# Low parts of the last weights at other places on VectorE, two of them taken from GpSimd, and one rectification ahead of the expert choice

## The chip, the cores and the metric

The kernel runs on one core of a Trainium2 chip. Five engines work side by side from queues of their own and meet at semaphores: TensorE (PE in the rows; its weight loads are PEld), VectorE (DVE), ScalarE (ACT), GpSimd (POOL) and SyncE (SP), which issues the transfers. The metric is the device time of one execution, in microseconds.

## The reference, cut to what matters

Two decoder layers act on x, 4 batches of 256 positions with 256 features. The change lies in the last three steps of the second layer:

```python
x = x + _L1_attn_ref(_layernorm(x), ...)     # its last step: einsum('bno,fo->bnf', gate * out, w_out)
x = x + _L1_xattn_ref(ctx_512, _layernorm(x), L1_xattn_W, L1_xattn_b)
...
def _L1_ffn_ref(x, Wg, W0a, b0a, W0b, b0b, W1a, b1a, W1b, b1b):
    scores = softmax(einsum('bsh,eh->bse', x, Wg)); top_expert = argmax(scores)
    h0 = gelu(einsum('bsh,fh->bsf', x, W0a) + b0a);  out0 = einsum('bsf,hf->bsh', h0, W0b) + b0b
    h1 = relu(einsum('bsh,fh->bsf', x, W1a) + b1a);  out1 = einsum('bsf,hf->bsh', h1, W1b) + b1b
    mask0 = (top_expert == 0)
    return out0 * mask0 + out1 * (1 - mask0)
x = x + _L1_ffn_ref(_layernorm(x), ...)
```

Both experts are computed for every position, and one of the two results is chosen.

## The kernel before, in words

Each engine's program is written out by hand, instruction by instruction, with explicit waits on semaphores; no scheduler or planner orders anything, so an engine's queue is the order of the code. An instruction that waits holds up all that is behind it on its engine.

In the last stretch, batch follows batch. A product of high precision is made of three fast ones: each operand is split into a high part (a rounded copy) and a low part (the original minus the high part), and `product3` multiplies high by high, low by high and high by low. The high parts are copies on ScalarE; the low parts are subtractions with two inputs in SBUF, on VectorE or on GpSimd.

- **Output projection of the attention** (`project_heads`, `project_batch`): batches 0 and 1 are multiplied at full precision, batches 2 and 3 by `product3`, two halves t of a batch after each other, 48 products of 256 columns each. It needs the low parts of the output weights, `wol`, in four quarters: `weights_low(q)`, one subtraction of 128x1024 each, writes over the quarter of `wo` that batch 1's products have just used, so it waits until these are through (`wo_used`, for the last quarter `y1_ready`). Batch 3 also waits for the low parts of the heads (`heads_low(3, ...)`).
- **Norms** (`second_norms(n)` on VectorE): add the projection of batch n to x (`add_linear`), statistics, normalise, add the neighbour product (`add_pair`), statistics again, normalise again into `xn`. The reciprocal root between statistics and normalise is a small operation on GpSimd, `root`. TensorE turns `xn` (`transpose_norm`), ScalarE copies it out as `xh`, and VectorE makes `xl` (`low_part`).
- **Experts**: `up(b)` on TensorE writes the hidden layer of both experts to PSUM, 24 `product3` products each. ScalarE makes expert 0's hidden layer (`f0`, gelu), VectorE expert 1's (`relu_hidden(b)`, tile `hidden`), ScalarE the high parts `fh`, VectorE the low part of expert 0 (`gelu_low`), GpSimd that of expert 1 (`relu_low`, for batch 3 VectorE). `up(b)`'s second half for batch b waits until `relu_hidden(b - 1)` has emptied its banks. `down_experts(b)` multiplies by the second weights; it needs `fbh`, `fbl` (the low parts of those weights, one per expert, 128x1024 each), `gelu_low(b)`, `relu_low(b)` for its second half, and for b of 2 and more that `combine(b - 2)` is through.
- **Choice and sum**: `choose(b)` computes two scores per position on VectorE (four products with a sum, tile `junk`, and two small operations); `combine(b)` picks and adds to x, from where SyncE stores it.

The lines that the steps below name: 728 to 737 statistics and normalise, 1013 `heads_low`, 1028 `add_linear`, 1047 `relu_hidden`, 1056 to 1058 `combine`, 1066 to 1071 `choose`, 1076 and 1081 `gelu_low`, 1092 `weights_low` on VectorE; 521 `root`, 701 `split_down`, 706 `relu_low` on GpSimd; 1415 to 1417 `product3` on TensorE.

Of the kernel before, what the change touches and what calls it, by code (L numbers as in the profile page):

```python
# [16 lines left out]
F32 = mybir.dt.float32  # L17
# [47 lines left out]
def decoder(nc, a, sorted_in, sorted_out, out):  # L65
    ctx = ExitStack()
    with ctx:
# [161 lines left out]
        fb = sb("fb", [P, 2, FB, E])  # L229
# [6 lines left out]
        fbh = sb("fbh", [P, 2, FB, E], F32R)  # L236
# [18 lines left out]
        fbl = (fbl0, sb("fbl1", [P, FB, E], F32R))  # L255
# [237 lines left out]
        def _(pool):  # L493
# [72 lines left out]
            for n in range(STEPS + TAIL):  # L566
                b, h = divmod(n, H0)
# [128 lines left out]
            pool.tensor_tensor(rms[:], ms[:], rhalf[:], ALU.pow).then_inc(rms_ready, 1)  # L696
            split_up(1)

            def split_down(i):
                pool.wait_ge(late_high, 5)  # L700
                pool.tensor_tensor(fbl[i][:], fb[:, i], fbh[:, i].bitcast(F32), ALU.subtract).then_inc(fa_split, 1)

            def relu_low(b):
                pool.wait_ge(fh_ready, 2 * b + 2)
                wait_past(pool, f_ready, 2 * b - 2)
# [1 line left out]
                    .then_inc(fl1_ready, 1)  # L707

            for b in range(B):
                if b == 2:  # L710
                    split_down(0)
                    split_down(1)
                root(4 * B + 2 * b, b % 2)
                if b == B - 1:
                    relu_low(0)
                root(4 * B + 2 * b + 1, b % 2)
# [5 lines left out]
        def _(dve):  # L722
            ln = Chain(dve, ln_step)

            def norm_stats(link, src, slot, n_sem=var_ready):

                for t in range(TB):
                    last = dve.bn_stats(stats[:, slot, t, :], src[t])  # L728
                link(last)
                for t in range(TB):  # L730
                    last = dve.bn_aggr(mv[:, slot, t, :], stats[:, slot, t, :])
                link(last)
                dve.tensor_scalar(ve[:, slot, :], mv[:, slot, :, 1], EPS, None, ALU.add).then_inc(var_ready, 1)
# [7 lines left out]
            def tiles(buf, b):  # L741
                return [buf[:, TB * b + t, :] for t in range(TB)]
# [109 lines left out]
            for n in range(STEPS + TAIL):  # L852
                b, h = divmod(n, H0)
# [179 lines left out]
            def add_pair(b):  # L1033

                dve.wait_ge(rstd_ready, 4 * B + 2 * b + 1)
                l45(normalise(tiles(xn, b), tiles(x, b), b % 2))
                xb = x[:, TB * b:TB * b + TB, :]
                l45(dve.scalar_tensor_tensor(xb, xn[:, TB * b:TB * b + TB, :], 1.0 - 0.6, xb, ALU.mult, ALU.add))
                dve.wait_ge(pair_out, TB * b + TB)
                l45(dve.scalar_tensor_tensor(xb, pair[:, TB * b:TB * b + TB, :], 0.6, xb, ALU.mult, ALU.add))  # L1040
# [19 lines left out]
            def choose(b):  # L1060

                dve.wait_ge(xn_ready, TB * (3 * B + b + 1))
                dve.wait_ge(fg_in, 16)
                for t in range(TB * b, TB * b + TB):
                    for e in range(2):
                        last = dve.tensor_tensor_reduce(junk[:], xn[:, t, :], fgrow[:, e, :], 1.0, 0.0, ALU.mult, ALU.add,
                                                        lg2[:, t, e:e + 1])
                        ch(last)
                tb = slice(TB * b, TB * b + TB)
                ch(dve.tensor_tensor(choice[:, tb, 0:1], lg2[:, tb, 0:1], lg2[:, tb, 1:2], ALU.is_ge))  # L1070
                ch(dve.tensor_scalar(choice[:, tb, 1:2], choice[:, tb, 0:1], -1.0, 1.0, ALU.mult, ALU.add))
# [13 lines left out]
            def weights_low(q):  # L1085

                if q < 3:
                    dve.wait_ge(wo_used, q + 1)
                else:
                    dve.wait_ge(y1_ready, 2)  # L1090
                part = slice(q * H1 // 4, (q + 1) * H1 // 4)
                dve.tensor_tensor(wol[:, part, :], wo[:, part, :], woh[:, part, :].bitcast(F32), ALU.subtract).then_inc(late_low, 1)

            def second_norms(n):

                add_linear(n)
                norm_stats(l45, tiles(x, n), n % 2)
                if n == 0:
                    weights_low(0)
                if n == B - 1:  # L1100
                    low_part(3 * B + n - 1, n - 1)
                    gelu_low(0)
                add_pair(n)
                norm_stats(l45, tiles(x, n), n % 2)
                if n == 0:
                    weights_low(1)
                if n == 1:
                    low_part(3 * B, 0)
                dve.wait_ge(rstd_ready, 4 * B + 2 * n + 2)
                normalise(tiles(xn, n), tiles(x, n), n % 2).then_inc(xn_ready, TB)  # L1110

            second_norms(0)
            for q in (2, 3):
                weights_low(q)
            second_norms(1)
            dve.wait_ge(late_high, 6)
            heads_low(3, 0)
            heads_low(3, 1)
            choose(0)
            dve.wait_ge(facol_in, 32)  # L1120
            second_norms(2)
            low_part(3 * B + 1, 1)
            relu_hidden(0)
            second_norms(3)
            relu_hidden(1)
            gelu_low(1)
            low_part(3 * B + 3, 3)
            choose(1)
            choose(2)
            combine(0)  # L1130
            choose(3)
            relu_hidden(2)
            gelu_low(2)
            combine(1)
            relu_hidden(3)
            gelu_low(3)
# [824 lines left out]
```

## Time and profile before

| what | us |
| --- | --- |
| median of 3 runs | 704.28 |
| lowest and highest | 704.27, 709.03 |
| the profiled execution: its own time | 706.36 |
| the profiled execution: span from first to last instruction | 704.6 |
| TensorE busy in the span | 653.5 (93%) |
| VectorE busy | 316.5 (45%) |
| ScalarE busy | 288.3 (41%) |
| GpSimd busy | 256.5 (36%) |

The times of the rows below count from the span's start. The profiled execution's own time holds 1.8 us that lie around the span. Mean granted TensorE clock over the span: 0.979.

### The profile page before, as it was taken

The numbers are of one execution on the slowest core, as the hardware profiler recorded it, in microseconds if no ns is written. First come the engines' busy times: TensorE is split into PE (matmuls) and PEld (weight loads), VectorE is DVE, ScalarE is ACT, GpSimd is POOL, SyncE is SP. The second block draws the span as 40 slices with busy tenths as digits, with TensorE's granted clock in tenths as the row PEclk, the third lists the DMA queues.
The fourth block names the chain that finished last, engine by engine and source line by source line (L and its number), as shares of the span: only waits on it lengthen the run. The fifth ranks groups of instructions, "written<-read, shape, count | busy, mean of one in ns | idle before, by whom it ended". The sixth has DMA issues, their size and how long they took to land.

```text
span 704.6 us, 10898 instructions
## 1 busy us (share of the span) xinstructions
PE 653.5 (93%) x3838; PEld 536.0 (76%) x3838; DVE 316.5 (45%) x929; ACT 288.3 (41%) x627; POOL 256.5 (36%) x269
## 2 busy tenths in 40 slices
PE   7979889897879999888999999999999999988987
PEld 5966667574646666586888888888888888888987
DVE  5989989854312111171212121212121221389897
ACT  6478978853312222254333333333333333520431
POOL 6138755511400000256557434344444412322220
PEclk9999999999799999999999999999999999999998
DMA  8350000005920111115101010110100005000001
GB/s 269 123 173 2 2 1 1 1 1 192 367 98 30 46 46 45 46 47 180 37 23 39 29 53 23 36 37 22 37 22 0 0 1 165 1 0 1 2 16 45
DMA packets 25049, 39.80 MB, mean 56 GB/s; under 512 B 3184, under 2 KB 17712, under 8 KB 24880
## 3 DMA queue, kind: packets, MB, share of 16 engines
q1 hardware_dynamic: 24240, 37.17, 16.1%
q0 software_dynamic: 768, 2.10, 0.9%
q8 instruction: 24, 0.39, 0.2%
q14 instruction: 17, 0.14, 0.1%
HBM read 33.23 MB, written 6.03 MB: 56 GB/s over the span
## 4 chain that ended last, share of the span: by engine, by line
PE 64%; DVE 17%; ACT 6%; issue 5%; POOL 4%; DMA 2%; SPq 0%; DVEq 0%; POOLq 0%; ACTq 0%
PE banks L1415 11%; PE banks L1417 10%; PE banks L1416 10%; PE banks L1642 8%; PE banks L1747 4%; PE banks L1736 4%; PE banks L1658 4%; PE banks L1805 2%; PE banks L1737 2%; PE banks L1748 2%; DVE xn L737 2%; DVE stats L728 2%; DVE work L763 1%; PE banks L1513 1%; ACT pr L1230 1%
## 5 line engine op out<-in xcount | busy, mean ns | idle before, releaser
L982 DVE TENSOR_TENSOR masked<-banks,decay 128x768 f32<-128x768 f32 x32 | 30.6, 957 | 154.0 <-PE banks L1737 154.0
L655 POOL TENSOR_TENSOR square_sum<-square_sum,squares 128x512 f32<-128x512 f32 x32 | 41.2, 1287 | 131.6 <-ACT squares L1333 131.6
L1415 PE MATMUL banks<-xh,wh 128*128 128x512 f32 x192 | 78.6, 410 | 1.4 <-DVE xl L747 1.4
L1417 PE MATMUL banks<-xh,wl 128*128 128x512 f32 x192 | 75.8, 395 | 0.0
L1416 PE MATMUL banks<-xl,wh 128*128 128x512 f32 x192 | 75.7, 394 | 0.0
L1642 PE MATMUL banks<-gu,xgT 128*128 x120 | 55.9, 610 | 1.8 <-ACT xgT L1267 1.8
L577 POOL TENSOR_TENSOR qm<-qT,headmask 128x256 f32<-128x256 f32 x64 | 38.6, 619 | 36.7 <-PE banks L1506 33.1
L989 DVE SCALAR_TENSOR_TENSOR heads<-gd,banks 128x512 f32 (+1 forms) x32 | 22.0, 687 | 63.8 <-PE banks L1748 63.8
L1333 ACT ACTIVATE squares<-banks 128x512 f32<-128x512 f32 x32 | 19.2, 599 | 64.4 <-DVE heads L989 64.4
L1513 PE MATMUL banks<-ident,pr 128*128 128x128 f32 x192 | 33.0, 282 | 12.1 <-ACT prT L1237 11.3
L1513 PEld LDWEIGHTS banks<-ident,pr 128*128 128x128 f32 x192 | 22.9, 143 | 26.3 <-ACT pr L1230 21.0
L1417 PEld LDWEIGHTS banks<-xh,wl 128*128 128x128 f32 x192 | 36.1, 188 | 8.8
L1642 PEld LDWEIGHTS banks<-gu,xgT 128*128 128x128 f32 x120 | 23.2, 196 | 25.7 <-issue 25.1
L1415 PEld LDWEIGHTS banks<-xh,wh 128*128 128x128 f32 x192 | 36.1, 188 | 8.5 <-DVE xl L747 1.6
L1416 PEld LDWEIGHTS banks<-xl,wh 128*128 128x128 f32 x192 | 36.1, 188 | 6.9
L1506 PE MATMUL banks<-kT,qm 128*128 128x256 f32 x128 | 38.8, 385 | 0.0
L1415 PE MATMUL banks<-vh,xh 128*128 128x256 f32 x128 | 37.2, 291 | 1.1 <-ACT vd L1327 1.1
L1747 PE MATMUL banks<-masked,vd 128*128 128x256 f32 x128 | 38.2, 380 | 0.0
L1736 PE MATMUL banks<-qd,kd 128*128 128x256 f32 x128 | 38.2, 380 | 0.0
L931 DVE TENSOR_TENSOR rh<-banks,rgate 128x512 f32<-128x512 f32 x15 | 10.4, 692 | 59.6 <-PE banks L1651 36.8
L606 POOL IOTA distance<- 128x256 f32 x1 | 0.3, 350 | 100.6 <-PE banks L1658 100.6
L1272 ACT ACTIVATE rgate<-banks 128x512 f32<-128x512 f32 x15 | 9.0, 598 | 66.5 <-PE banks L1642 66.5
(279 smaller groups left out, 1810.8 us busy)
## 6 DMA issues: line engine op xcount, KB each, us to landing
gu<-in_gu SPq DMA_DIRECT2D x8, 1024.0 KB, 9.1
head_raw<-in_heads SPq DMA_DIRECT2D x16, 384.0 KB, 3.0
dn<-in_dn SPq DMA_DIRECT2D x8, 512.0 KB, 10.1
v_raw<-in_vpairs SPq DMA_DIRECT2D x8, 256.0 KB, 2.7
wo<-in_wo SPq DMA_DIRECT2D x1, 2048.0 KB, 7.8
sorted_in<-zero_row SPq DMA_DIRECT2D x15, 128.0 KB, 3.8
xg<-sorted_in SPq DMA_DIRECT2D x15, 128.0 KB, 2.2
sorted_out<-yb SPq DMA_DIRECT2D x15, 128.0 KB, 1.7
```

The source lines that it names most:

```text
L577: pool.tensor_tensor(qm[:, n % QM, :], qT[:, h // HB, ds(b * S, S)], headmask[:, TURN[h % HB]:TURN[h % HB] + 1].broadcast_to([P, S]), ALU. ...
L655: pool.tensor_tensor(square_sum[:, half], square_sum[:, half], squares[:, half], ALU.add)\
L982: dve.tensor_tensor(masked[:, p], banks[:, 4:6, 0:S + P], decay[:, ds(h, 1), :].broadcast_to([P, TB, S + P]), ALU.mult).then_inc(masked_re ...
L1415: pe.matmul(dst, lh, rh, start=first, stop=False)
L1416: pe.matmul(dst, lh, rl, start=False, stop=False)
L1417: return pe.matmul(dst, ll, rh, start=False, stop=last)
L1506: pe.matmul(bank[:, P:3 * P], qm[:, n % QM, P:2 * P], kT[:, h // HB, ds(b * S, S)], start=True, stop=True).then_inc(s_ready, 1)
L1513: last = pe.transpose(ps[2 + n % 2][:, i * P:(i + 1) * P], pr[:, n % PR, i * P:(i + 1) * P], ident[:])
L1642: last = pe.matmul(ps[1 + 4 * (j % 2) + bank][:], xgT[:, j % 2, k, :], gu[:, ds(e, 1), k, bank * FI:(bank + 1) * FI], start=(k == 0), stop ...
L1658: last = pe.matmul(ps[4][:, 0:E], rhT[:, j % 2, m, :], dn[:, ds(e, 1), m, :], start=(m == 0), stop=(m == FB - 1))
L1736: pe.matmul(ps[4 + j][:, 0:S], kd[:, i, c0:c0 + P], qd[:, i, c0:c0 + S], start=True, stop=True)
L1747: pe.matmul(ps[6 + p][:, j * S:(j + 1) * S], vd[:, t, i * D1:(i + 1) * D1], masked[:, p, j, 0:S], start=True, stop=False)
```

## The change

`weights_low(1)` moves up directly behind `weights_low(0)`; `weights_low(2)` and `weights_low(3)`, which stood between the norms of batch 0 and batch 1, move into the norms of batch 0. The two subtractions that make `fbl` leave GpSimd (`split_down`, ahead of the roots of batch 2) and become `down_low(0)` and `down_low(1)` on VectorE, between `choose(0)` and the norms of batch 3. `choose(0)` moves behind the norms of batch 2, `low_part` and `relu_hidden(0)`. Near the end `relu_hidden(2)` moves ahead of `choose(2)`, and `gelu_low(2)` ahead of `choose(3)`. No operation is added or removed in all.

```diff
--- before.py
+++ after.py
@@ -696,10 +696,6 @@
             pool.tensor_tensor(rms[:], ms[:], rhalf[:], ALU.pow).then_inc(rms_ready, 1)
             split_up(1)
 
-            def split_down(i):
-                pool.wait_ge(late_high, 5)
-                pool.tensor_tensor(fbl[i][:], fb[:, i], fbh[:, i].bitcast(F32), ALU.subtract).then_inc(fa_split, 1)
-
             def relu_low(b):
                 pool.wait_ge(fh_ready, 2 * b + 2)
                 wait_past(pool, f_ready, 2 * b - 2)
@@ -707,9 +703,6 @@
                     .then_inc(fl1_ready, 1)
 
             for b in range(B):
-                if b == 2:
-                    split_down(0)
-                    split_down(1)
                 root(4 * B + 2 * b, b % 2)
                 if b == B - 1:
                     relu_low(0)
@@ -1097,40 +1090,48 @@
                 norm_stats(l45, tiles(x, n), n % 2)
                 if n == 0:
                     weights_low(0)
+                    weights_low(1)
                 if n == B - 1:
                     low_part(3 * B + n - 1, n - 1)
                     gelu_low(0)
                 add_pair(n)
+                if n == 0:
+                    weights_low(2)
                 norm_stats(l45, tiles(x, n), n % 2)
                 if n == 0:
-                    weights_low(1)
+                    weights_low(3)
                 if n == 1:
                     low_part(3 * B, 0)
                 dve.wait_ge(rstd_ready, 4 * B + 2 * n + 2)
                 normalise(tiles(xn, n), tiles(x, n), n % 2).then_inc(xn_ready, TB)
 
+            def down_low(i):
+                dve.wait_ge(late_high, 5)
+                dve.wait_ge(fa_split, 2 + i)
+                dve.tensor_tensor(fbl[i][:], fb[:, i], fbh[:, i].bitcast(F32), ALU.subtract).then_inc(fa_split, 1)
+
             second_norms(0)
-            for q in (2, 3):
-                weights_low(q)
             second_norms(1)
             dve.wait_ge(late_high, 6)
             heads_low(3, 0)
             heads_low(3, 1)
-            choose(0)
             dve.wait_ge(facol_in, 32)
             second_norms(2)
             low_part(3 * B + 1, 1)
             relu_hidden(0)
+            choose(0)
+            down_low(0)
+            down_low(1)
             second_norms(3)
             relu_hidden(1)
             gelu_low(1)
             low_part(3 * B + 3, 3)
             choose(1)
+            relu_hidden(2)
             choose(2)
             combine(0)
+            gelu_low(2)
             choose(3)
-            relu_hidden(2)
-            gelu_low(2)
             combine(1)
             relu_hidden(3)
             gelu_low(3)
```

On VectorE, from the low part of the first quarter of the output weights (`wol`) to the first operation of batch 1's norms (`x<-banks,rms,x`). Before:

```order
L1092 TENSOR_TENSOR wol<-wo,woh 128x1024
L737 TENSOR_SCALAR xn<-x,mv,rstd 128x256 x2
L1038 SCALAR_TENSOR_TENSOR x<-xn,x 128x512
L1040 SCALAR_TENSOR_TENSOR x<-pair,x 128x512
L728 BN_STATS stats<-x 128x6 x2
L731 BN_AGGR mv<-stats 128x2 x2
L733 TENSOR_SCALAR ve<-mv 128x2
L1092 TENSOR_TENSOR wol<-wo,woh 128x1024
L737 TENSOR_SCALAR xn<-x,mv,rstd 128x256 x2
L1092 TENSOR_TENSOR wol<-wo,woh 128x1024 x2
L1028 SCALAR_TENSOR_TENSOR x<-banks,rms,x 128x256 x2
```

Now:

```order
L1085 TENSOR_TENSOR wol<-wo,woh 128x1024 x2
L730 TENSOR_SCALAR xn<-x,mv,rstd 128x256 x2
L1031 SCALAR_TENSOR_TENSOR x<-xn,x 128x512
L1033 SCALAR_TENSOR_TENSOR x<-pair,x 128x512
L1085 TENSOR_TENSOR wol<-wo,woh 128x1024
L721 BN_STATS stats<-x 128x6 x2
L724 BN_AGGR mv<-stats 128x2 x2
L726 TENSOR_SCALAR ve<-mv 128x2
L1085 TENSOR_TENSOR wol<-wo,woh 128x1024
L730 TENSOR_SCALAR xn<-x,mv,rstd 128x256 x2
L1021 SCALAR_TENSOR_TENSOR x<-banks,rms,x 128x256 x2
```

The second quarter now stands beside the first, the third ahead of the second statistics, the fourth in the second quarter's old place, and nothing stands between the last normalise and batch 1.

On GpSimd, the roots (`rstd`) of the norms and the low parts of the experts' second weights (`fbl`) and of the rectified hidden layer (`fl`). Before:

```order
L690 TENSOR_TENSOR fal<-fa,fah 128x1024
L521 TENSOR_TENSOR rstd<-ve,mhalf 128x2 x4
L701 TENSOR_TENSOR fbl_151<-fb,fbh 128x1024
L701 TENSOR_TENSOR fbl_169<-fb,fbh 128x1024
L521 TENSOR_TENSOR rstd<-ve,mhalf 128x2 x3
L706 TENSOR_TENSOR fl<-hidden,fh 128x1024
```

Now:

```order
L690 TENSOR_TENSOR fal<-fa,fah 128x1024
L521 TENSOR_TENSOR rstd<-ve,mhalf 128x2 x7
L702 TENSOR_TENSOR fl<-hidden,fh 128x1024
L521 TENSOR_TENSOR rstd<-ve,mhalf 128x2
L702 TENSOR_TENSOR fl<-hidden,fh 128x1024 x2
```

The two `fbl` subtractions are gone between the fourth and the fifth root; seven roots now follow each other.

On VectorE, from the end of batch 2's norms to batch 3's first operations. Before:

```order
L737 TENSOR_SCALAR xn<-x,mv,rstd 128x256 x2
L747 TENSOR_TENSOR xl<-banks,xh 128x2x256
L1047 TENSOR_SCALAR hidden<-banks,facol 128x256 x4
L1028 SCALAR_TENSOR_TENSOR x<-banks,rms,x 128x256 x2
L728 BN_STATS stats<-x 128x6 x2
L731 BN_AGGR mv<-stats 128x2 x2
L733 TENSOR_SCALAR ve<-mv 128x2
```

Now (the first three rows end `choose(0)`, which follows `hidden`):

```order
L1059 ISA lg_162 128x1
L1063 TENSOR_TENSOR choice<-lg_162 128x2
L1064 TENSOR_SCALAR choice<-choice 128x2
L1111 TENSOR_TENSOR fbl_151<-fb,fbh 128x1024
L1111 TENSOR_TENSOR fbl_169<-fb,fbh 128x1024
L1021 SCALAR_TENSOR_TENSOR x<-banks,rms,x 128x256 x2
L721 BN_STATS stats<-x 128x6 x2
L724 BN_AGGR mv<-stats 128x2 x2
L726 TENSOR_SCALAR ve<-mv 128x2
```

`choose(0)` and the two `fbl` subtractions now stand between `relu_hidden(0)` (`hidden`) and batch 3's first operation.

## Rows read from the trace of the kernel before

**Rows 1.** Stretches: length, busy time (records) of PE, PEld, DVE, ACT, POOL, clock, DMA.

```profile
620.00:628.00 8.00, 5.75 (x46) 5.35 (x45) 7.26 (x15) 3.62 (x1) 1.60 (x1) 1.00 0.00 0
645.00:648.00 3.00, 3.00 (x16) 3.00 (x15) 2.08 (x8) 0.00 (x0) 0.70 (x1) 0.51 0.00 0
668.57:674.11 5.54, 5.54 (x52) 5.54 (x51) 5.46 (x10) 3.98 (x7) 2.41 (x1) 1.00 0.02 3
674.11:679.82 5.71, 5.71 (x50) 5.71 (x49) 5.27 (x19) 0.20 (x1) 0.00 (x0) 1.00 0.00 0
685.50:689.00 3.50, 3.50 (x19) 3.50 (x18) 3.43 (x5) 2.60 (x6) 2.38 (x1) 0.52 0.02 5
```

**Rows 2.** Timeline of GpSimd: start, duration, instruction, idle time before and its releaser.

```profile
616.60 1.61 POOL L521 TENSOR_TENSOR rstd<-ve,mhalf 128x2 f32<-128x2 f32 x1
...
628.56 0.70 POOL L521 TENSOR_TENSOR rstd<-ve,mhalf 128x2 f32<-128x2 f32 x1 [5.18 <-DVE ve L733]
...
633.49 4.79 POOL L701 TENSOR_TENSOR fbl<-fb,fbh 128x1024 fp32r<-128x1024 f32 x2
...
685.66 2.38 POOL L706 TENSOR_TENSOR fl<-hidden,fh 128x1024 fp32r<-128x1024 f32 x1 [12.78 <-ACT fh L1391]
```

**Rows 3.** Timeline of VectorE from the first low weights to the low heads.

```profile
616.43 1.21 DVE L1092 TENSOR_TENSOR wol<-wo,woh 128x1024 fp32r<-128x1024 f32 x1
618.24 0.73 DVE L737 TENSOR_SCALAR xn<-x,mv,rstd 128x256 f32<-128x256 f32 x2 [0.60 <-POOL rstd L521]
...
621.60 1.22 DVE L1092 TENSOR_TENSOR wol<-wo,woh 128x1024 fp32r<-128x1024 f32 x1
...
626.34 0.87 DVE L1028 SCALAR_TENSOR_TENSOR x<-banks,rms,x 128x256 f32<-128x256 f32 x2
...
633.56 4.87 DVE L737 TENSOR_SCALAR xn<-x,mv,rstd 128x256 f32<-128x256 f32 x2 [0.22 <-POOL rstd L521]
638.35 4.48 DVE L1013 TENSOR_TENSOR head_parts<-heads,head_parts 128x2048 fp32r<-128x2048 f32 x2
```

**Rows 4.** Timeline of TensorE, the waits of the last stretch and the last product.

```profile
622.88 0.39 PE L1415 MATMUL banks<-woh,head_parts 128*128 128x256 f32 x1 [1.48 <-DVE wol L1092]
...
625.34 0.39 PE L1415 MATMUL banks<-woh,head_parts 128*128 128x256 f32 x1 [0.77 <-DVE wol L1092]
...
642.98 0.35 PE L1415 MATMUL banks<-woh,head_parts 128*128 128x256 f32 x1 [2.85 <-DVE head_parts L1013]
...
684.54 0.39 PE L1415 MATMUL banks<-xh,fah 128*128 128x256 f32 x1 [1.82 <-DVE hidden L1047]
...
694.66 0.28 PE L1415 MATMUL banks<-fbh,fh 128*128 128x256 f32 x1
```

**Rows 5.** Timeline of VectorE, batches 2 and 3.

```profile
642.75 0.41 DVE L1066 CUSTOM_DVE_ANT_0 junk<-xn,fgrow 128x256 f32<-128x256 f32 x1
...
645.00 0.88 DVE L1028 SCALAR_TENSOR_TENSOR x<-banks,rms,x 128x256 f32<-128x256 f32 x2
...
656.67 0.87 DVE L1028 SCALAR_TENSOR_TENSOR x<-banks,rms,x 128x256 f32<-128x256 f32 x2 [1.53 <-PE banks L1417]
...
659.32 1.21 DVE L1076 TENSOR_TENSOR fl<-hidden,fh 128x1024 fp32r<-128x1024 f32 x1
...
666.81 0.73 DVE L737 TENSOR_SCALAR xn<-x,mv,rstd 128x256 f32<-128x256 f32 x2 [0.81 <-POOL rstd L521]
```

**Rows 6.** Timeline of VectorE, from the third rectification to the end.

```profile
682.83 1.66 DVE L1047 TENSOR_SCALAR hidden<-banks,facol 128x256 f32<-128x256 f32 x4
...
686.25 2.07 DVE L1057 SCALAR_TENSOR_TENSOR x<-y,choice,x 128x256 f32<-128x256 f32 x1
...
691.97 1.22 DVE L1076 TENSOR_TENSOR fl<-hidden,fh 128x1024 fp32r<-128x1024 f32 x1
...
699.10 0.69 DVE L1056 TENSOR_TENSOR y<-banks,fbrow 128x512 f32<-128x512 f32 x1 [1.41 <-PE banks L1417]
...
701.99 0.48 DVE L1058 SCALAR_TENSOR_TENSOR x<-y,choice,x 128x256 f32<-128x256 f32 x1
```

## Prediction

> **What bounds the kernel now.** The diff touches nothing ahead of 616 us of the span, so I looked at the stretches from there on first, then at the idle times of TensorE, then at what VectorE and GpSimd do in them. TensorE works through this stretch at 1.00 of its clock, but for two stretches at 0.51 and 0.52 [rows 1], which is its level of 1.2 instead of 2.4 GHz. Its four waits that matter are all for VectorE [rows 4]: 1.48 and 0.77 us for quarters of `wol`, 2.85 us for the low heads (until 642.98), 1.82 us for the third `hidden` (until 684.54). Ahead of the two half-speed stretches TensorE had been idle for 2.85 and 1.82 us; after 1.48 and 0.77 it kept 1.00 [rows 1, 4]. VectorE itself is nearly always busy here (5.46 of 5.54 us in one stretch of [rows 1]). It waits for TensorE only twice, 1.53 us before batch 3 [rows 5] and 1.41 us before the last `combine` [rows 6]. So two engines close to each other bound the end: VectorE, whose queue is full, and TensorE, which its lateness stops.
>
> The oddest row is VectorE's last normalise of batch 1: two operations that take 0.73 us elsewhere took 4.87, from 633.56 to 638.43 [rows 3]. GpSimd ran the two `fbl` subtractions from 633.49 to 638.28 [rows 2]. The same meets a VectorE operation at 686.25, 2.07 us long where its like at the end takes 0.48 [rows 6]; GpSimd's `fl` ran from 685.66 to 688.04 [rows 2]. It goes both ways: a root on GpSimd takes 0.70 us with no such company and took 1.61 beside a `wol` subtraction of VectorE [rows 2, 3]. While one of the two engines works on SBUF in these forms, the other stands.
>
> **Part 1, the quarters of `wol`.** A quarter costs 1.21 us [rows 3]. Two now stand between statistics and normalise of batch 0. The first ended at 617.64, GpSimd's root could finish only then and the normalise started at 618.24, so a second one in front of it moves the normalise by 1.2 us, to 619.45. The third quarter adds 1.2 behind `add_pair`. The fourth takes the place of the second, which started at 621.60; it starts 2.4 us later, at 624.0, and ends at 625.2. Batch 0's norms end 2.4 us later too, but the two quarters that stood behind them are gone: batch 1 started at 626.34, and now at 626.55 (the second normalise would have ended at 624.14, plus 2.4). That is **0.2 us later** for VectorE. A product of 256 columns takes TensorE 0.12 us (5.54 to 5.71 for 48 [rows 1]), so four heads, 12 products, take 1.44; it stood at 621.40 (622.88 less 1.48) and had 12 heads left, so it reaches the last four heads at 624.3 and waits some 0.9 us for the fourth quarter in place of 2.25: it leaves this batch up to 1.5 us earlier. This is worth nothing by itself, since a later product waits for the same VectorE.
>
> The Trainium skill ("GPSIMD Engine Reference", section "8. Key points") says that GpSimd shares its SBUF interfaces with VectorE and contends with VectorE instructions in a 2-port mode or with two SBUF inputs. By that rule the moved subtractions hold GpSimd's root off as well, now for two quarters in a row, and the normalise starts at 619.45; without it the root would run beside them and the normalise follow at 618.85, 0.6 us better. The trace agrees with the rule: 1.61 us for the root in place of 0.70.
>
> **Part 2, `fbl` from GpSimd to VectorE.** The normalise of batch 1 starts 0.2 later and takes 0.73 instead of 4.87: the low heads start at 638.35 + 0.2 - 4.1 = 634.45 and end, 4.48 later, at 638.9 (before 642.83), **3.9 us earlier**. TensorE stood ready at 640.1 (642.98 less 2.85) and, with up to 1.5 from part 1, now comes between 638.7 and 640.1; I take 639.1, as its `up(0)` also waits for VectorE. Its wait of 2.85 us and the half-speed stretch behind it go away; at 1.2 GHz 256 columns take 0.213 instead of 0.118 us, a stretch of about 3.5 us [rows 1] holds 16 such products, and they cost 16 x 0.095 = 1.5 us. Batch 3's projection, 2 x 48 products and a short turning between, 11.5 to 12 us, then ends at about 651.1.
>
> The cost: two subtractions of 128x1024 on VectorE. The trace of before has none of `fbl` there; the same shape with two SBUF inputs takes 1.21 us three times [rows 3, 5, 6], and GpSimd's rate of 2.4 [rows 2] is the far end. I take 1.2 each, 2.4 together; nothing of GpSimd is due beside them, as its next root waits for batch 3's statistics.
>
> **Part 3, `choose(0)` behind `relu_hidden(0)`.** It takes 2.25 us (642.75 to 645.00 [rows 5]). Batch 2's norms start at 638.95 in place of 645.00. All that follows keeps its length until the end of `relu_hidden(0)`, which before ended 1.53 us ahead of 656.67, at 655.14; now at 649.1. Then `choose(0)`, to 651.35, and `fbl`, to **653.75**: batch 3's norms start there instead of at 656.67, 2.9 us earlier. TensorE has the projection by 651.1, so the wait of 1.53 is swallowed and VectorE is the later of the two.
>
> TensorE then does `up(1)` and reaches `down_experts(0)` at about 657.1; `gelu_low(0)`, at 659.32 with 1.21 before, now ends at 657.6: a wait of 0.5. The next turning needs the last normalise of batch 3 (666.81 and 0.73, now ending at 664.65); TensorE, with 5.7 us for a down product [rows 1], is there at 663.3 and waits 1.35. Both are shorter than the 1.48 that left the clock alone. `up(2)`, 5.54 us [rows 1], ends at 670.5.
>
> **Part 4, `relu_hidden(2)` ahead of `choose(2)`.** In VectorE's order it goes ahead of two `choose` (2 x 2.25) and one `combine` (3.37, as the last one from 699.10 to 702.47 [rows 6]), 7.9 us; with the 2.9 of part 3 it starts at 682.83 - 2.9 - 7.9 = 672.0, after `up(2)`. TensorE needs it at 676.2 + 2.8 = 679.0 for the second half of `up(3)`: the wait of 1.82 and the second half-speed stretch (1.5) go away. Its low part on GpSimd, which came 1.2 us after the rectification (685.66 after 684.49) and stood in the way of a `combine` for 1.6 us, now falls at 674.9 into `choose(2)`, whose operations have two SBUF inputs. The price lies between 0 (VectorE goes ahead throughout) and 2.4; VectorE stood behind GpSimd in the rows above, so I take 2.2, 0.6 worse than before.
>
> `gelu_low(3)`, at 691.97 + 1.22 before, then ends at 693.19 - 2.9 + 0.6 = **690.9**: the sum of VectorE's work up to it is the same. TensorE: `down_experts(1)` to 676.2, `up(3)` to 681.7, then `down_experts(2)` from `gelu_low(2)` (672.0 + 1.65 + 2.25 + 2.2 + 3.37 + 1.2 = 682.7) to 688.4. There it waits **2.5 us** for `gelu_low(3)`. Before, the last down products started at 694.66 without a wait; now at 690.95, 3.7 us earlier.
>
> **The sum.** A wait of 2.5 us lies between the two (1.82, 2.85) that a half-speed stretch followed, so I let one follow here: 16 products more slowly, 1.5 us. The last `combine` follows TensorE and VectorE ends 3.7 - 1.5 = 2.2 us earlier, at 700.3 in place of 702.47; the last store behind it keeps its 2.1 us. The profiled execution took 706.36 with a span of 704.6, 2.1 us above the median of the runs; 704.16 by its own time, and by the median 704.28 - 2.2 = **702.1 us**.
>
> **Rivals.** (a) The clock stays at 1.00 in the last products. Then VectorE sets the end by itself: 690.9, 1.2 for the last low part, 2 x 3.37 for two `combine` make 698.8, 3.7 earlier: **700.6**. For it: the granted clock did not fall after every wait. Against: both waits of this length brought it down.
>
> (b) VectorE and GpSimd meet worse. Three `fl` subtractions stay on GpSimd, and at 633.56 two VectorE operations stood one behind each of two GpSimd ones. If the three cost 1.2 more in all (half a `fl`), `gelu_low(3)` comes at 692.1 and the end is 1.0 earlier than before: **703.3**.
>
> (c) Slower: the last down products run at half speed throughout. 48 products of 0.213 are 10.2 us from 690.95, and the result for the last tile comes at 701.3 instead of about 700.6; VectorE needs 1.7 after it and ends at 703.1: 0.6 later, **704.9**. It decides when more than 42 of the 48 run slowly. Against: both half-speed stretches of before were short, with full speed behind them.
>
> (d) The change does not do what it says: the 4.87 us aren't GpSimd's doing and stay, while 2.4 are added. `gelu_low(3)` then ends at 695.0, no wait falls before it, and 695.0 + 1.2 + 6.74 = 702.9, 0.5 later: **704.8**. Against: start and end of both rows agree within 0.2 us [rows 2, 3].
>
> **How the numbers follow.** The forecast has 0.48, (a) 0.26, (b) 0.13, (c) 0.05, (d) 0.04. The last 0.04 go to the far ends of the unknown costs: with no price in part 4 there is no wait left before the last products, and the end, 2.2 earlier than in (a), gives 698.4; with `fbl` at GpSimd's 2.4 each all comes 2.4 later than forecast, 704.5. The forecast with 1.3 to 2.4 in part 4 spans 701.2 to 702.3; with (a) below and (b) above, the range is 700.3 to 703.4. No case moves the time by 7 us, so within 1%, which is about what a measurement can tell from no change, gets 0.96, and either side 0.02 for what I have not seen.
>
> **What would show it.** Right: the last normalise of batch 1 at about 0.75 us, two `fbl` rows of 1.2 on VectorE near 651 to 654, no half-speed stretch at 645 and none at 686, TensorE waiting some 2.5 us ahead of its last 48 products and a half-speed stretch in these. Wrong: a normalise still over 4 us; `fbl` at 2.4; a wait of TensorE for `wol` that has grown above 2.25; a root of batch 0 that takes much more than 2.8; VectorE idle for more than 1 us between 654 and 690.

## The result, and the profile after

The changed kernel took **701.11 us**, the median of 15 runs (699.17 to 708.74), against 704.74 (700.92 to 709.03) for 15 runs of the kernel before. The ratio is 0.9946 with a 95% interval of 0.9921 to 0.9971: 3.8 us less, and between 2.0 and 5.6. That lies within 1%, as forecast, and inside the range; the forecast itself, 702.1, was about 1 us too high. The profiled execution took 700.38 us, with a span of 698.6 and a mean granted clock of 0.988 (before: 0.979).

Single executions of either kernel scatter by more than the change is worth, and part of this comes from ahead of the changed code: the first operation of batch 0's norms began between 611.85 and 615.29 us in the traces of this study, and at 613.02 and 614.87 in two traces of the same kernel, the one after. So the traces are compared by **the stretch**: from that first operation (`x<-banks,rms,x`) to the end of the last `combine`, both on VectorE. VectorE of the kernel before, the first operation:

```profile
614.19 0.48 DVE L1028 SCALAR_TENSOR_TENSOR x<-banks,rms,x 128x256 f32<-128x256 f32 x1 [1.57 <-POOL rms L696]
```

From there to 702.47 [rows 6] it is 88.28 us.

VectorE of the kernel after, the operations that answer to [rows 3, 5, 6]: start, duration, instruction, idle time before and its releaser.

```profile
613.02 0.88 DVE L1021 SCALAR_TENSOR_TENSOR x<-banks,rms,x 128x256 f32<-128x256 f32 x2 [1.56 <-POOL rms L696]
...
615.26 2.35 DVE L1085 TENSOR_TENSOR wol<-wo,woh 128x1024 fp32r<-128x1024 f32 x2
617.53 0.73 DVE L730 TENSOR_SCALAR xn<-x,mv,rstd 128x256 f32<-128x256 f32 x2
...
624.49 0.87 DVE L1021 SCALAR_TENSOR_TENSOR x<-banks,rms,x 128x256 f32<-128x256 f32 x2
...
631.72 0.74 DVE L730 TENSOR_SCALAR xn<-x,mv,rstd 128x256 f32<-128x256 f32 x2 [0.22 <-POOL rstd L521]
632.38 4.49 DVE L1006 TENSOR_TENSOR head_parts<-heads,head_parts 128x2048 fp32r<-128x2048 f32 x2
...
649.08 2.56 DVE L1111 TENSOR_TENSOR fbl<-fb,fbh 128x1024 fp32r<-128x1024 f32 x2
651.56 0.87 DVE L1021 SCALAR_TENSOR_TENSOR x<-banks,rms,x 128x256 f32<-128x256 f32 x2
...
672.67 2.52 DVE L1059 CUSTOM_DVE_ANT_0 junk<-xn,fgrow 128x256 f32<-128x256 f32 x1
...
687.19 1.22 DVE L1069 TENSOR_TENSOR fl<-hidden,fh 128x1024 fp32r<-128x1024 f32 x1
...
693.12 0.69 DVE L1049 TENSOR_TENSOR y<-banks,fbrow 128x512 f32<-128x512 f32 x1 [0.21 <-PE banks L1418]
...
696.02 0.48 DVE L1051 SCALAR_TENSOR_TENSOR x<-y,choice,x 128x256 f32<-128x256 f32 x1
```

The end is 696.02 + 0.48 = 696.50, the stretch **83.48 us, 4.8 shorter**. The normalise that took 4.87 takes 0.74 (631.72). The two `fbl` take 2.56 on VectorE (649.08), where its idle time of 1.53 before batch 3 used to be. One `junk` of `choose(2)` takes 2.52 where its like took 0.41 [rows 5]; GpSimd's rows say why:

GpSimd of the kernel after, answering to [rows 2].

```profile
615.43 1.61 POOL L521 TENSOR_TENSOR rstd<-ve,mhalf 128x2 f32<-128x2 f32 x1
...
672.53 2.38 POOL L702 TENSOR_TENSOR fl<-hidden,fh 128x1024 fp32r<-128x1024 f32 x1 [4.95 <-ACT fh L1392]
```

GpSimd's `fl` ran from 672.53 to 674.91, `junk` from 672.67 to 675.19. Of TensorE's waits of [rows 4] only 0.20 us for `wol` are left; two waits stand at new places, for batch 3's last normalised rows (`xn`) and ahead of the last products (waits of 0.52 us and less are left out but for the first):

TensorE of the kernel after.

```profile
623.31 0.39 PE L1416 MATMUL banks<-woh,head_parts 128*128 128x256 f32 x1 [0.20 <-DVE wol L1085]
...
662.49 0.66 PE L1426 MATMUL banks<-ident,xn 128*128 128x128 f32 x4 [1.02 <-DVE xn L730]
...
688.55 0.36 PE L1416 MATMUL banks<-fbh,fh 128*128 128x256 f32 x1 [2.37 <-DVE fl L1069]
```

Stretches of the kernel after, with the columns of [rows 1] (length, busy time and records of PE, PEld, DVE, ACT, POOL, then the clock and the transfers): the place of the first half-speed stretch of before, and the last products.

```profile
645.00:648.00 3.00, 3.00 (x28) 3.00 (x27) 2.93 (x10) 1.96 (x5) 0.00 (x0) 1.00 0.02 5
688.60:694.20 5.60, 5.60 (x47) 5.60 (x48) 5.21 (x9) 0.00 (x0) 0.00 (x0) 1.00 0.14 46
```

There is no half-speed stretch left, not even behind the wait of 2.37 us, where the prediction had put one. VectorE waits only 0.21 us for the last products (693.12; before 1.41): VectorE's queue now sets the end, at the last products by way of TensorE's wait of 2.37 us for it.

### The profile page after: what moved, and what is told of

It reads as the page before. It is cut to its first block, busy times and chain, and to the rows that moved or that the text cites. A ratio compares the mean times of both kernels' runs of the same rounds, so it can differ in the third digit from the quotient of the medians.

```text
span 698.6 us, 10902 instructions
## 1 busy us (share of the span) xinstructions
PE 651.3 (93%) x3838; PEld 533.1 (76%) x3838; DVE 314.0 (45%) x931; ACT 288.4 (41%) x627; POOL 251.3 (36%) x267
## 4 chain that ended last, share of the span: by engine, by line
PE 64%; DVE 18%; ACT 6%; issue 4%; POOL 3%; DMA 3%; SPq 0%; DVEq 0%; POOLq 0%; ACTq 0%
PE banks L1416 10%; PE banks L1418 9%; PE banks L1417 9%; PE banks L1643 7%; PE banks L1748 4%; PE banks L1737 4%; PE banks L1659 4%; PE banks L1806 2%; PE banks L1749 2%; PE banks L1738 2%; DMA sd<-in_sd 2%; PE banks L1514 2%; DVE work L756 2%; DVE stats L721 2%; PE banks L1507 1%
## 5 line engine op out<-in xcount | busy, mean ns | idle before, releaser
L1643 PE MATMUL banks<-gu,xgT 128*128 x120 | 54.2, 595 | 1.8 <-ACT xgT L1268 1.8
L1418 PE MATMUL banks<-vh,xl 128*128 128x256 f32 x128 | 35.8, 280 | 0.0
```

The costliest lines, as they stand in the source:

```text
L1418: return pe.matmul(dst, ll, rh, start=False, stop=last)
L1643: last = pe.matmul(ps[1 + 4 * (j % 2) + bank][:], xgT[:, j % 2, k, :], gu[:, ds(e, 1), k, bank * FI:(bank + 1) * FI], start=(k == 0), stop ...
```

## The experiments

**Theory 1**: VectorE's queue sets the end, and the time comes from work that stands behind GpSimd there; the low clock of TensorE is a price on top. **Theory 2**: the half-speed stretches are what is lost, and whatever removes a long wait of TensorE gains. Each kernel below is measured twice: by its time against the kernel before, and by the stretch in its trace. An effect of 1 us is visible only in the second. A stretch is that of a single trace; the two of the kernel after agree within 0.06 us, but a half-speed stretch that comes in one trace and not in another can move it by some 1.5 us (see all but `fbl`).

| kernel | ratio to before, 95% | start, end of the stretch | stretch |
| --- | --- | --- | --- |
| before | | 614.19, 702.47 | 88.28 |
| after | 0.9946 (0.9921 to 0.9971) | 613.02, 696.50 | 83.48 |
| after once more | 0.9934 (0.9903 to 0.9964) | 614.87, 698.29 | 83.42 |
| `fbl` alone | 0.9978 (0.9940 to 1.0016) | 615.21, 700.49 | 85.28 |
| `wol` alone | 1.0005 (0.9972 to 1.0038) | 611.85, 700.58 | 88.73 |
| `choose(0)` alone | 1.0013 (0.9978 to 1.0048) | 614.39, 702.80 | 88.41 |
| rectification alone | 1.0020 (0.9988 to 1.0052) | 614.03, 703.13 | 89.10 |
| all but `fbl` | 1.0025 (0.9989 to 1.0061) | 613.66, 701.79 | 88.13 |
| all but the rectification | 0.9921 (0.9885 to 0.9956) | 612.80, 696.88 | 84.08 |
| after, rectified on ScalarE | 0.9925 (0.9888 to 0.9963) | 614.21, 696.45 | 82.24 |
| after, filler products | 0.9959 (0.9923 to 0.9995) | 612.40, 695.89 | 83.49 |
| after, low parts on VectorE | 0.9912 (0.9879 to 0.9945) | 615.01, 697.04 | 82.03 |
| after, rectified on ScalarE and low parts on VectorE | 0.9871 (0.9823 to 0.9920) | 615.29, 694.26 | 78.97 |

### One part at a time

**`fbl` alone**, the kernel before with the two subtractions moved:

```diff
             for b in range(B):
-                if b == 2:
-                    split_down(0)
-                    split_down(1)
                 root(4 * B + 2 * b, b % 2)
...
             relu_hidden(0)
+            down_low(0)
+            down_low(1)
             second_norms(3)
```

> The kernel before with one part of the change: the two fbl subtractions move from GpSimd to VectorE, ahead of the norms of batch 3. Measure: the last stretch, from the first add_linear of batch 0 to the end of the last combine on VectorE, 88.28 us before and 83.48 after. Theory 1 (VectorE's queue sets the end, and the change takes 4.1 us of standing behind GpSimd out of it): the stretch falls to 83.5 to 84.5, nearly all of the gain, TensorE starts its last 48 products about 4.5 us earlier and waits for gelu_low(3) before them. Theory 2 (the gain is TensorE's, two waits with half-speed stretches behind them): only the first wait goes, with 1.5 us of half speed, so the stretch stays above 86, and the wait of 1.82 us for the third rectification stays with its half-speed stretch.

The stretch is 3.0 us shorter; the time, 0.9978, can't be told from 1. TensorE's wait for the low heads is gone, the one for the third `hidden` stays and has grown from 1.82 to 2.19:

TensorE of this kernel, its only wait above 1 us behind batch 1.

```profile
682.47 0.58 PE L1415 MATMUL banks<-xh,fah 128*128 128x256 f32 x1 [2.19 <-DVE hidden L1040]
```

The stretch of time behind it.

```profile
682.90:685.60 2.70, 2.70 (x14) 2.70 (x14) 2.66 (x3) 2.61 (x6) 2.01 (x1) 0.50 0.02 6
```

Clock 0.50, the level of 1.2 GHz: the half-speed stretch is still there, and yet most of what there was to gain has come. 85.28 lies between the two forecasts and inside neither: theory 1 had put down too much for this part alone.

**`wol` alone**:

```diff
                     weights_low(0)
+                    weights_low(1)
...
                 add_pair(n)
+                if n == 0:
+                    weights_low(2)
                 norm_stats(l45, tiles(x, n), n % 2)
                 if n == 0:
-                    weights_low(1)
+                    weights_low(3)
...
             second_norms(0)
-            for q in (2, 3):
-                weights_low(q)
```

> The kernel before with only the quarters of wol moved. Theory 1: VectorE starts batch 1 some 0.7 us earlier, as in the changed kernel, and keeps 0.5 to 0.7 of it to the end: a stretch of 87.6. Theory 2 and the prediction's own reckoning (0.2 us later on VectorE): 88.3 to 88.5. In both the normalise of 4.9 us stays.

Batch 1 starts 11.46 us into the stretch (before: 626.34 - 614.19 = 12.15), 0.69 earlier, and nothing comes of it:

VectorE and, in the second fence, TensorE of this kernel.

```profile
630.53 4.86 DVE L737 TENSOR_SCALAR xn<-x,mv,rstd 128x256 f32<-128x256 f32 x2 [0.22 <-POOL rstd L521]
```

```profile
639.94 0.55 PE L1416 MATMUL banks<-woh,head_parts 128*128 128x256 f32 x1 [3.87 <-DVE head_parts L1013]
```

The normalise still stands behind `fbl`, for 4.86 us. TensorE is there 639.94 - 3.87 - 611.85 = 24.2 us into the stretch (before: 642.98 - 2.85 - 614.19 = 25.9) and waits 3.87 in place of 2.85 for the low heads. Behind this longer wait half speed lasts longer as well: 0.50 from 639.0 to 645.5 us, where the kernel before had it from 644.5 to 647.5.

A part of this stretch, with the columns of [rows 1].

```profile
640.40:645.00 4.60, 4.60 (x24) 4.60 (x24) 3.51 (x16) 0.00 (x0) 0.70 (x1) 0.50 0.00 0
```

From the end of the wait to batch 3's first operation on VectorE it is 654.67 - 639.94 = 14.73 us (before: 656.67 - 642.98 = 13.69), so the 0.69 is lost again. The stretch of 88.73 lies above both forecasts, and theory 1's 87.6 is the one further off.

**`choose(0)` alone**:

```diff
             heads_low(3, 1)
-            choose(0)
...
             relu_hidden(0)
+            choose(0)
             second_norms(3)
```

> The kernel before with only choose(0) moved behind relu_hidden(0). Theory 1: VectorE's batch 2 starts 2.25 us earlier, but batch 3 still waits for TensorE's projection, which waits for the low heads as before: VectorE has lost its 1.53 us of waiting and nothing at the end moves, a stretch of 88.0 to 88.5, with the wait of 2.85 and the normalise of 4.9 us unchanged. Rival (the choice itself is worth its 2.25 us): 86.

Nothing: 88.41, as theory 1 had it. The waits are 2.88 and 1.82 us, each with a half-speed stretch behind it.

**The rectification alone**:

```diff
             choose(1)
+            relu_hidden(2)
             choose(2)
             combine(0)
-            choose(3)
-            relu_hidden(2)
             gelu_low(2)
+            choose(3)
             combine(1)
```

> The kernel before with only relu_hidden(2) moved ahead of choose(2) and gelu_low(2) ahead of choose(3). Theory 1: TensorE's wait of 1.82 us and the half-speed stretch behind it go, but VectorE's work up to gelu_low(3) is the same, so TensorE waits there instead: a stretch of 87.5 to 89. Theory 2: 3.3 us of waiting and half speed are gone from the end: 85.

By theory 2 this had to gain (85); the stretch is 0.8 longer, just beyond theory 1's 87.5 to 89. The wait of 1.82 us is gone from 684.54 and stands as 2.30 in front of the last products, with the half-speed stretch behind it:

TensorE of this kernel, ahead of the last products.

```profile
693.71 0.36 PE L1415 MATMUL banks<-fbh,fh 128*128 128x256 f32 x1 [2.30 <-DVE fl L1076]
```

The stretch of time behind it.

```profile
694.95:697.90 2.95, 2.95 (x16) 2.95 (x16) 2.81 (x6) 0.00 (x0) 0.00 (x0) 0.50 0.13 44
```

A wait of TensorE that VectorE's lateness makes is not removed by serving it first: VectorE's work up to `gelu_low(3)` is the same, and TensorE meets the delay at the next place.

### All but one part

**All but `fbl`**, the kernel after with `split_down` back on GpSimd:

```diff
             for b in range(B):
+                if b == 2:
+                    split_down(0)
+                    split_down(1)
                 root(4 * B + 2 * b, b % 2)
...
             choose(0)
-            down_low(0)
-            down_low(1)
             second_norms(3)
```

> The changed kernel with the fbl subtractions back on GpSimd ahead of the roots of batch 2. Theory 1: the normalise takes 4.9 us again, the low heads come 4.1 us later, 2.4 us of VectorE's work are gone later on, and the stretch is 86 to 87 in place of 83.5. Theory 2: the third rectification is early enough to save 3.3 us, one half-speed stretch comes back: 85.

The whole gain is gone but 0.15 us: 88.13, the time 1.0025. So the change without `fbl` is worth nothing, and `fbl` without the rest 3.0 of 4.8. The loss is larger than either theory had it (86 to 87, and 85). About 1 us of it is the clock, as with `wol` alone: TensorE waits 3.86 us for the low heads, the clock is at 0.50 from 641.5 to 647.5 us, and batch 3 starts 656.73 - 641.77 = 14.96 us after the wait (before: 13.69). Its last products tell something else:

TensorE of this kernel, ahead of the last products.

```profile
693.86 0.36 PE L1416 MATMUL banks<-fbh,fh 128*128 128x256 f32 x1 [2.29 <-DVE fl L1076]
```

The stretch of time behind it.

```profile
693.90:699.50 5.60, 5.60 (x47) 5.60 (x48) 5.21 (x9) 0.00 (x0) 0.00 (x0) 1.00 0.14 46
```

The same wait at the same place as with the rectification alone, 2.29 against 2.30 us, and this time the clock stayed at 1.00. From the first of these products to the end it is 701.79 - 693.86 = 7.93 us here and 703.13 - 693.71 = 9.42 there: a half-speed stretch costs **1.49 us**, the 1.5 of the prediction. Whether one comes is another matter.

**All but the rectification**, the kernel after with `relu_hidden(2)` and `gelu_low(2)` behind `choose(3)` again, beside the unchanged **after once more**:

```diff
             choose(1)
-            relu_hidden(2)
             choose(2)
             combine(0)
-            gelu_low(2)
             choose(3)
+            relu_hidden(2)
+            gelu_low(2)
             combine(1)
```

> The changed kernel once more, to see whether its wait of 2.37 us ahead of the last 48 products is followed by half speed in another execution. If it is chance: a stretch of 83.5 (clock 1.00) or of 84.9 to 85.0 (half speed for 3.4 us behind the wait). If the wait is too short to bring the clock down: 83.5 again.

> The changed kernel with relu_hidden(2) and gelu_low(2) back behind choose(3). Theory 1 as sharpened by the first four runs (each of the two late arrivals of VectorE hides the other, and whichever remains stops TensorE): as fbl alone, less the 0.7 us of the wol quarters: TensorE waits some 2 us for the third rectification, and the stretch is 83.5 to 84.6 at full clock, 84.6 to 85.3 with half speed behind the wait. Theory 2: 3.3 us more than the changed kernel, 86.8.

Once more, the kernel after has its wait of 2.37 us ahead of the last products, and the clock stays at 1.00 behind it. Without the rectification's move TensorE waits earlier instead:

TensorE of the kernel without the rectification's move.

```profile
678.99 0.38 PE L1416 MATMUL banks<-xh,fah 128*128 128x256 f32 x1 [2.18 <-DVE hidden L1040]
```

A stretch behind it.

```profile
680.70:683.60 2.90, 2.90 (x15) 2.90 (x15) 2.86 (x3) 1.84 (x4) 1.80 (x1) 0.50 0.02 6
```

Here a half-speed stretch came, and still the whole is only 0.6 us longer (84.08 against 83.42 and 83.48), the time no worse (0.9921 against 0.9934). The last products are late enough to hold VectorE up once:

VectorE of this kernel, the last `y`.

```profile
693.51 0.69 DVE L1049 TENSOR_TENSOR y<-banks,fbrow 128x512 f32<-128x512 f32 x1 [1.36 <-PE banks L1418]
```

It waits 1.36 us there (after: 0.21). So the stretch is 0.6 us shorter with the rectification's move once `fbl` is off GpSimd, and 0.8 longer without that. But the first pair has a half-speed stretch on one side alone, and the second has it at different places, so what the move is worth at an equal clock is not shown. Theory 1 had the stretch at 84.6 to 85.3 with half speed behind the wait, 0.5 too long; theory 2 had 86.8.

### More of the same mechanism

If VectorE's queue sets the end, two things should help beyond the change: less work on VectorE, and no meeting with GpSimd.

**After, rectified on ScalarE**: the four `relu_hidden` go from VectorE to ScalarE, which has room (its busy time is 41%). ScalarE's order changes with it: from batch 1 on, each hidden layer is followed at once by its high part.

```diff
-            def relu_hidden(b):
-                dve.wait_ge(up_ready, 2 * b + 2)
...
-                    last = dve.tensor_scalar(f1[:, b % 2, m, :], ps[4 + m // 2][:, (m % 2) * S:(m % 2 + 1) * S],
-                                             facol[:, FB + m:FB + m + 1], 0.0, ALU.add, ALU.max)
...
+            def relu_hidden(b):
+                act.wait_ge(up_ready, 2 * b + 2)
...
+                    last = act.activation(f1[:, b % 2, m, :], ps[4 + m // 2][:, (m % 2) * S:(m % 2 + 1) * S], ACT.Relu,
+                                          bias=facol[:, FB + m:FB + m + 1])
```

> The changed kernel with all four rectifications on ScalarE (an activation with the bias, in place of VectorE's addition and maximum), each followed there by its high part. Theory 1 (VectorE's queue is the bound): 4 x 1.65 us leave VectorE, the wait of 2.37 ahead of the last products goes, and the stretch falls to 79.5 to 81.0, 2.5 to 4 us below the changed kernel. Theory 2 (TensorE and its clock are the bound): only waits of more than 1.5 us matter, of which one of 2.37 with no half speed behind it is left, so 81 to 83.5.

It takes 6.6 us (4 x 1.65) off VectorE and shortens the stretch by 1.2. Theory 1 had 79.5 to 81.0; the measured 82.24 lies in theory 2's 81 to 83.5, so by itself this kernel speaks for theory 2. Where the rest went is in three rows. Batch 3's last normalise now falls beside a `fl` of GpSimd, and at the end VectorE waits for TensorE:

VectorE and, in the second fence, TensorE of this kernel.

```profile
661.30 2.76 DVE L730 TENSOR_SCALAR xn<-x,mv,rstd 128x256 f32<-128x256 f32 x2 [0.81 <-POOL rstd L521]
...
693.08 0.69 DVE L1041 TENSOR_TENSOR y<-banks,fbrow 128x512 f32<-128x512 f32 x1 [2.35 <-PE banks L1421]
```

```profile
664.12 0.66 PE L1429 MATMUL banks<-ident,xn 128*128 128x128 f32 x4 [2.00 <-DVE xn L730]
```

The normalise takes 2.76 instead of 0.74, TensorE waits 2.00 for it, and a half-speed stretch follows:

```profile
665.40:668.30 2.90, 2.90 (x15) 2.90 (x15) 2.66 (x11) 0.01 (x1) 0.00 (x0) 0.50 0.02 6
```

With less to do, VectorE then has 2.35 us to spare before the last `y`: TensorE is what is late. Ahead of that VectorE also waits 1.43 us for ScalarE's last high part (`fh`, at 685.76).

**After, filler products**: nine products of 128 columns ahead of the last `down_experts`, to keep TensorE busy during the wait. They compute nothing of the reference.

```diff
+            pe.wait_ge(f0_out, B)
+            for i in range(9):
+                pe.matmul(ps[0][:, 0:P], ones[:], ident[:], start=True, stop=True)
             down_experts(B - 1)
```

> The changed kernel with nine products of ones and the unit matrix (128 columns, full precision, to a free bank) ahead of the last down products, where TensorE waits 2.37 us. Nobody waits for them. If half speed behind that wait happens in some executions and costs 1.5 us there, the executions that it hits come down and the median falls by 0 to 0.7 us; the stretch is 83.5 in any execution. If the fillers run longer than the wait, up to 0.5 us is lost.

TensorE of this kernel, ahead of the last products.

```profile
685.42 2.17 PE L1909 MATMUL banks<-ident,ones 128*128 128x128 f32 x18
687.95 0.36 PE L1416 MATMUL banks<-fbh,fh 128*128 128x256 f32 x1 [0.36 <-DVE fl L1069]
```

The nine are recorded as 18. The wait is down to 0.36 us, the last products start where they did (687.95 - 612.40 = 75.55 us into the stretch; after, 688.55 - 613.02 = 75.53), and the stretch is the same. Filling a wait for VectorE gains nothing where the clock stays at 1.00 without it.

**After, low parts on VectorE**: `relu_low` of batches 0 to 2 leaves GpSimd, so that VectorE meets no subtraction of GpSimd in batch 3 or later, at the price of three subtractions of 1.2 us.

```diff
-            def relu_low(b):
-                pool.wait_ge(fh_ready, 2 * b + 2)
...
+            def relu_low(b):
+                dve.wait_ge(fh_ready, 2 * b + 2)
...
                     low_part(3 * B, 0)
+                if n == B - 1:
+                    relu_low(0)
...
+            relu_low(1)
             relu_hidden(2)
             choose(2)
+            relu_low(2)
             combine(0)
```

> The changed kernel with GpSimd's three remaining subtractions (the low parts of the rectified hidden layers of batches 0 to 2) on VectorE as well: that of batch 0 behind the second statistics of batch 3, the others behind choose(1) and choose(2). In the changed kernel three operations of VectorE take 2.81, 2.21 and 2.52 us where 0.73, 0.42 and 0.42 are usual, 6.0 us too long in all. Theory 1 (VectorE stands while GpSimd works on SBUF): 6.0 less, 3 x 1.2 more and some 0.8 more for a root that now waits for a subtraction: gelu_low(3) 1.6 us earlier, a stretch of 81.5 to 82.5. Rival (those operations are long for another reason): 3.6 us more on VectorE, a stretch of 87.

VectorE and, in the second fence, TensorE of this kernel.

```profile
657.32 0.73 DVE L720 TENSOR_SCALAR xn<-x,mv,rstd 128x256 f32<-128x256 f32 x2
```

```profile
661.96 0.39 PE L1416 MATMUL banks<-fbh,fh 128*128 128x256 f32 x1 [1.31 <-DVE fl L1059]
...
689.11 0.36 PE L1416 MATMUL banks<-fbh,fh 128*128 128x256 f32 x1 [1.10 <-DVE fl L1065]
```

VectorE does 3.6 us more and the stretch gets 1.4 us *shorter* (82.03): the normalise that met the first `fl` takes 0.73, and of the three long operations of the kernel after (2.81, 2.21 and 2.52) none is left. This is what theory 1 had (81.5 to 82.5); its rival had 87. TensorE's two waits, 1.31 and 1.10, have no half-speed stretch behind them.

**Both together**, the edits of the two kernels above:

> Both together: rectifications on ScalarE, and their low parts on VectorE. Theory 1: VectorE, relieved of 6.6 us by the first and of standing still by the second, gives batch 3's last normalised rows before TensorE needs them, so the wait of 2.00 us that the kernel with ScalarE's rectifications had, and the half speed behind it, go: TensorE works without a wait of over 0.5 us to the end, a stretch of 78.5 to 80, 3.5 to 5 us below the changed kernel. Theory 2 (TensorE's clock decides, wherever VectorE stands): the same kernel falls by the 1.5 us of half speed alone, 80.7.

TensorE of this kernel, the last of its three waits for VectorE from 616 us on (the others are 0.19 and 0.37 us).

```profile
660.69 0.38 PE L1419 MATMUL banks<-fbh,fh 128*128 128x256 f32 x1 [0.31 <-DVE fl L1051]
```

The stretch of this kernel, but for 0.7 us at its start.

```profile
616.00:694.00 78.00, 75.42 (x616) 74.02 (x614) 66.98 (x155) 28.00 (x46) 9.88 (x9) 1.00 0.04 13
```

78.97 us, 4.5 shorter than after, though the two alone gave 1.2 and 1.4, and inside theory 1's 78.5 to 80 (theory 2: 80.7). The kernel after and the one with low parts on VectorE also ran at 1.00 from 616 us to the last product, so neither the 4.5 us nor the 1.4 come from the clock. The time is 698.07 us, the median of 6 runs, 0.9871 (0.9823 to 0.9920) of the kernel before: the shortest of all, and its interval lies below the ratios of both runs of the kernel after. VectorE has room again (66.98 of 78 us), and TensorE is busy for 75.42 of the 78 at a clock of 1.00 and sets the end.

## Why the prediction came out as it did

**What bounds the kernel**: told rightly. VectorE standing behind GpSimd is the cost (`fbl` alone 3.0 us, all but `fbl` 0.15), and theory 2 falls as the main account: it had the rectification alone gaining, and that kernel was 0.8 us longer, while the two kernels with the low parts on VectorE gained 1.4 and 4.5 us over the kernel after with no half-speed stretch on either side. The clock is more than a fixed price all the same: `wol` alone and all but `fbl` each lost about 1 us to a longer half-speed stretch.

**Part 1, the quarters of `wol`, was mis-sized.** The prediction had VectorE 0.2 us later at batch 1, because the root would be held off for two subtractions in a row and the normalise start 5.26 us into the stretch. It started at 617.53 - 613.02 = 4.51, and batch 1 at 11.47 in place of 12.36. The root was issued at 615.43 and ended at 617.04, 0.6 us after the end of the first subtraction (about 616.47) and in the middle of the second; the pair took 2.35 us, no more than two of 1.21 [rows 3]. So only the first one held it off, its rest ran beside the second unseen, and the 0.60 us for which the normalise used to wait for it are filled with work. The prediction's own alternative, 0.6 better, was the closer one. The experiment with `wol` alone shows the same 0.69 us. TensorE's wait for the last quarter is 0.20 us, where 0.9 was put down. The Trainium skill ("SBUF — State Buffer", section "SBUF: two separate sides") says that whichever of a GpSimd operation and a VectorE one in a 2-port performance mode or with two SBUF inputs starts first has the shared ports for the whole instruction and the other blocks. The trace agrees where `fbl` met a normalise, 4.87 us for two; a normalise has one tensor as input, and whether it runs in such a mode no run here shows. For the small root the trace agrees on one side only: it waited for the first subtraction, but its own 0.57 us cost the second nothing that shows.

**Part 2** went as told: the normalise at 0.74 (predicted 0.73), `fbl` at 2.56 (2.4), the low heads done 23.85 us into the stretch (24.7; the difference is part 1), and no half-speed stretch at 645.

**Part 3** went as told too: batch 3's norms at 651.56, 38.54 us into the stretch against 39.56, again part 1 and a little. VectorE is the later of the two there. Of the two waits put down behind it, 0.5 and 1.35 us, 0.28 and 1.02 were measured. That `choose(0)` alone gives nothing was not said, but follows: batch 3 waits for TensorE's projection, and the low heads that this one needs came no earlier.

**Part 4**: the wait of 1.82 went; the stall in `choose(2)` is 2.52 - 0.41 = 2.1 us (2.2); the wait ahead of the last products 2.37 (2.5); they start 75.53 us into the stretch (76.76). **The step that failed is the half-speed stretch behind that wait**: 1.5 us forecast, 0 measured, in both runs of the kernel after. The reason given, that the wait lies between two that such a stretch followed, was no sound one, as the runs now show: half speed followed waits of 1.82, 2.00, 2.18, 2.19, 2.30, 2.85 us and more, but not 2.29, 2.37 and 2.37, and none of 1.0 to 1.5. Length alone doesn't decide. What does is open: the filler products stood at a wait that no half speed followed without them either.

**The sum.** Predicted end of the stretch 86.1, measured 83.48: 1.5 of the 2.6 are the half-speed stretch, 0.9 part 1, the rest small. So the mechanism of rival (a) is what happened, with part 1 better on top. The forecast had 2.2 us less than before, and 3.8 were measured. That the median is only 1 us below the forecast is partly luck: the interval of the time is 3.6 us wide, and the kernel before came out at 704.74 in place of 704.28.

**Of the rivals**, (b) fell: the meeting in `choose(2)` cost 2.1 us, no more than was put down for it, and GpSimd's three `fl` together held VectorE up for 6.0 us (before: 5.7), 0.3 more where (b) has 1.8 and the forecast 0.6. (c) didn't come, as no half-speed stretch did. (d) is refuted by the 0.74 us, and by all but `fbl`.

## What to carry to other kernels

When an operation takes several times what its like takes elsewhere, look at what the neighbouring engine was doing in just that time: moving the neighbour's work onto the slower-looking queue can shorten that queue, as three more subtractions on VectorE did here (1.4 us less). Waits that one late engine causes are one delay that shows at several places; serving the first of them earlier moves it to the next, and edits that gain little alone can gain much together (1.2 and 1.4 alone, 4.5 both). Cost a fall of the clock as a chance with a price, and not as a certainty, wherever the waits that caused one overlap in length with those that didn't.

## What the runs showed of the hardware

- A GpSimd operation of 128x2 is held off by one VectorE subtraction and comes through at the change to the next, without a cost to that one (1.61 us, of which 0.57 beside the second).
- Two waits of TensorE of the same length at the same place (2.30 and 2.29 us ahead of the last products) were followed once by half speed and once not; the difference to the end was 1.49 us.
